# Count packs stored in three pieces, and DRAM rows of sums and tables ordered by partition, in a four-layer graph network kernel

**Profile.** The page is one execution under the profiler, slowest core; times in us unless marked ns, Lnnn a source line. Parts: engine busy times, 40 slices in busy tenths (PEclk is TensorE's granted clock), DMA queues, the critical chain, the costliest instruction groups (busy, mean ns, idle before and its releaser), DMA issues. The chain is left out here.

```text
span 8317.9 us, 134079 instructions
## 1 busy us (share of the span) xinstructions
PE 5061.5 (61%) x32092; PEld 3584.8 (43%) x32093; DVE 3892.7 (47%) x17797; ACT 1913.4 (23%) x5420; POOL 5494.2 (66%) x4518
## 2 busy tenths in 40 slices
PE   0566565565666656337758746911875874775885
PEld 0455454454544444214434445810443542443444
DVE  2766666566666656452232364325323325223324
ACT  1233333333334434231101001302110112000103
POOL 0677777777777767547757754166775774775773
PEclk5777878888888878669979967955997996997998
DMA  9566666666666666776644403723442543442542
GB/s 197 62 60 62 64 65 66 70 74 79 76 80 85 87 84 92 136 199 188 190 132 161 136 33 103 206 58 107 149 150 97 169 157 116 150 152 97 169 157 83
DMA packets 1061261, 956.18 MB, mean 115 GB/s; under 512 B 249108, under 2 KB 960379, under 8 KB 1060882
## 3 DMA queue, kind: packets, MB, share of 16 engines
q0 software_dynamic: 316896, 288.98, 23.1%
q1 hardware_dynamic: 386052, 491.25, 19.9%
q10 hardware_dynamic: 357934, 171.68, 10.8%
HBM read 606.42 MB, written 327.65 MB: 112 GB/s over the span
## 5 line engine op out<-in xcount | busy, mean ns | idle before, releaser
L760 POOL DMA_INDIRECT sums<-work,idx x1564 | 2476.6, 1583 | 987.7 <-issue 391.0
L727 POOL DMA_INDIRECT work<-table,src_t x2385 | 2438.4, 1022 | 940.3 <-issue 713.4
L1249 PE MATMUL pp<-shared 128*128 128x378 bf16 (+8 forms) x8820 | 1920.6, 372 | 528.2 <-DMA shared<-counts 220.0
L1249 PEld LDWEIGHTS pp<-shared 128*128 128x128 bf16 x8820 | 897.3, 102 | 1362.0 <-issue 558.4
L1233 PE MATMUL pp<-work 128*128 128x128 f32 x4770 | 739.5, 303 | 755.2 <-DMA work<-table,src_t 558.8
L1666 DVE TENSOR_TENSOR acc<-acc,pp 128x128 f32 x597 | 172.2, 288 | 2017.3 <-PE pp L1233 2015.9
L1233 PEld LDWEIGHTS pp<-work 128*128 128x128 f32 x4770 | 654.2, 208 | 945.5 <-DMA work<-table,src_t 717.6
L1149 PE MATMUL pp<-acc 128*128 128x130 f32 x3128 | 560.0, 334 | 513.8 <-ACT work L913 509.7
L977 ACT ACTIVATE shared<-shared 128x128 bf16<-128x128 f32 x588 | 180.5, 307 | 2424.6 <-DVE shared L1673 1591.6
L1149 PEld LDWEIGHTS pp<-acc 128*128 128x128 f32 x3128 | 490.0, 238 | 532.6 <-issue 532.5
L913 ACT ACTIVATE work<-pp 128x520 f32<-128x520 f32 x391 | 236.2, 604 | 1581.3 <-DMA sums<-work,idx 1559.7
(11 more groups left out here) (303 smaller groups left out, 7015.3 us busy)
## 6 DMA issues: line engine op xcount, KB each, us to landing
shared<-counts SPq DMA_DIRECT2D x84, 661.5 KB
work<-table,src_t POOLq DMA_INDIRECT x2385
shared<-counts SPq DMA_DIRECT2D x42, 882.0 KB
shared<-counts SPq DMA_DIRECT2D x42, 840.0 KB
shared<-counts SPq DMA_DIRECT2D x42, 798.0 KB
shared<-counts SPq DMA_DIRECT2D x42, 787.5 KB
shared<-counts SPq DMA_DIRECT2D x42, 756.0 KB
shared<-counts SPq DMA_DIRECT2D x42, 735.0 KB
```

Of the source, the lines that this page charges most:

```text
L727: pool.indirect_dma_start(out=msg[:, i % SLOTS, k, :], out_offset=None, in_=table, in_offset=bass.IndirectOffsetOnAxis(ap=src_t[:, at:at + ...
L760: pool.indirect_dma_start(out=sums0[k], out_offset=bass.IndirectOffsetOnAxis(ap=picked, axis=0), in_=rows, in_offset=None, bounds_check=NP ...
L1249: i = pe.matmul(bank[c][:, 0:COLS[n]].rearrange("p (k w) -> p k w", w=PACK * w), x3[:, b % 2, h, part3, :], ring[:, q % RING, 0:TB * COLS[ ...
```

**Starting point.**

| what | us |
|---|---|
| median of 3 runs | 8317.99 (8314.03 to 8325.55) |
| profiled execution, its own time | 8319.56 |
| its span, first to last instruction | 8317.9 |
| its mean granted TensorE clock | 0.811 |
| start, to the first scatter | 0 to 242 |
| layer 0 loop | 242 to 3470 |
| readback of the sums | 3472 to 3572 |
| layers 1 to 3 | 3572 to 8318 |

**Task.**

```python
x = _layernorm(x + _L0_gnn_ref(x, src, dst, edge_weight), axis=-1)
x = _layernorm(x + _L1_gnn_ref(x, src, dst, ...), axis=-1)   # graph convolution, mixture of 64 experts, batch norm
x = _layernorm(x + _L2_gnn_ref(x, src, dst), axis=-1)        # sum over in-edges and own row, scaled by degrees
x = _layernorm(x + _L3_gnn_ref(x, edge_index, ...), axis=-1) # sum over in-edges, two-layer perceptron
```

```python
gx = gamma * x_hyp
num = jax.ops.segment_sum(vals[:, None] * gx[cols], rows, num_segments=N_NODES)   # rows = src, cols = dst
den = jax.ops.segment_sum(vals * (gamma[:, 0] - 1.0)[cols], rows, num_segments=N_NODES)[:, None]
```

**Patch.**

1. **Packs in three pieces.** `keep_counts` stores nothing any more. A new `store_counts`, called in each group right after `keep_rows`, stores batches 0 to 4, 5 to 9 and 10 to 13 of the pack before (640, 640 and 512 of its 1792 DMA pieces) in the three groups that follow the pack. A stage buffer is written again when all three have landed. `spans` now writes out the first six groups of each of the ten widths, since there the pack before has another width.
2. **Sums by partition.** The row of a node in `sums0[k]` becomes (n % 128) * 98 + n // 128 for the scatter; the zero fill runs over 99 rows for each partition as 33 runs of 1560 bytes from a new constant `blank`, one DMA for each sum; SP issues its two before the first `store0`. The readback gets 3640 bytes in a run. (`table0` keeps its order.)
3. **Tables by partition.** `tables[1..3]` are stored and read in the same order, in runs of 3584 bytes; `src_t` is overwritten with the new row numbers at the end of layer 0.
4. **DVE.** Two more operations over 1564 columns in the preparation, one more after the loop.

```diff
+PIECES = ((0, 5), (5, 10), (10, NB))
+        blank = part(shared, 10820, (3 * T0W,))
-        r_in, ROWS0 = packed, 16 * DTURNS
+        r_in, ROWS0 = packed, len(PIECES) * 16 * DTURNS
         def spans(eng, body):
-            for s in range(SLOTS):
-                body(s, s, 0, 0)
             for n in range(len(SPANS)):
-                with eng.Fori(max(1, T0[n]), T0[n + 1]) as turn:
+                for s in range(SLOTS):
+                    body(T0[n] * SLOTS + s, s, T0[n], n, n if s >= PACK else n - 1)
+                with eng.Fori(T0[n] + 1, T0[n + 1]) as turn:
                     for s in range(SLOTS):
-                        body(turn * SLOTS + s, s, turn, n)
+                        body(turn * SLOTS + s, s, turn, n, n)
...
-            def clear_sums0(b, s, turn):
-                for k in range(KC // 2, KC):
-                    sp.dma_start(sums0[k].rearrange("(t p) d -> p t d", p=P)[:, tiles(b), :],
-                                 zeros[:, :].unsqueeze(1).to_broadcast([P, TB, T0W])).then_inc(sums_zero, 16)
...
+                sp.dma_start(sums0[k].rearrange("(p t) d -> p (t d)", p=P).rearrange("p (n m) -> p n m", m=3 * T0W),
+                             blank.unsqueeze(1).to_broadcast([P, (NT + 1) // 3, 3 * T0W])).then_inc(sums_zero, 16)
-            batches(sp, store0, clear_sums0, lags=(0, 0))
+            batches(sp, store0)
...
-                    sp.dma_start(parts0[:, s, k, :, :], sums0[k].rearrange("(t p) d -> p t d", p=P)[:, tiles(b), :])\
+                    sp.dma_start(parts0[:, s, k, :, :], sums0[k][0:NPAD, :].rearrange("(p t) d -> p t d", p=P)[:, tiles(b), :])\
...
-                view = tables[layer].rearrange("(t p) d -> p t d", p=P)
+                view = tables[layer].rearrange("(p t) d -> p t d", p=P)
...
-                if place == PACK - 1:
-                    size = TB * PACK * w
-                    act.wait_ge(evicted, u * SLICES + (EVICTED0 + SLICES))
-                    act.dma_start(counts_of[n].rearrange("b p c -> p b c")[:, :, ds(turn * (2 * size) + (buf - 2 * T0[n]) * size, size)],
-                                  stage[:, buf, 0:PACK * NT * w].rearrange("p (b c) -> p b c", b=NB)).then_inc(packed[buf], 16)
+            def store_counts(u, s, turn, n):
+                buf, place = 1 - s // PACK, s % PACK
+                size, nth = TB * PACK * WIDTH[n], (turn - buf) * 2 + buf
+                b0, b1 = PIECES[place]
+                if place == 0:
+                    act.wait_ge(evicted, u * SLICES + EVICTED0)
+                act.dma_start(counts_of[n].rearrange("b p c -> p b c")[:, b0:b1, ds(nth * size - 2 * T0[n] * size, size)],
+                              stage[:, buf, 0:NB * size].rearrange("p (b c) -> p b c", b=NB)[:, b0:b1, :]).then_inc(packed[buf], 16)
...
                 keep_rows(s % 3).then_inc(rows_ready, 1)
+                if stored is not None and stored >= 0:
+                    store_counts(g, s, turn, stored)
                 if n is not None:
                     keep_counts(g, s, turn, n)
...
-            dve.tensor_scalar(less_dump, src_t[:, :], col[:, 6:7], None, ALU.subtract).then_inc(bits_ready, 1)
+            dve.tensor_scalar(dst_n, bits_hi, 1.0 / P, None, ALU.mult).then_inc(bits_ready, 1)
+            dve.scalar_tensor_tensor(dst_n, bits_lo, float(NT), dst_n, ALU.mult, ALU.add).then_inc(bits_ready, 1)
+            dve.tensor_scalar(less_dump, dst_n, col[:, 6:7], None, ALU.subtract).then_inc(bits_ready, 1)
...
+            dve.tensor_scalar(src_t[:, :], less_dump, col[:, 6:7], None, ALU.add)
```

More of the change, by code:

```diff
@@ L183, in program @@
         key = part(shared, at0 + wide + 2 * P, (2 * NU,))
-        assert at0 + wide + 2 * P + 2 * NU <= 11392 and 4000 + wide <= 6192
+        assert at0 + wide + 2 * P + 2 * NU <= 10820 and 4000 + wide <= 6192
         iota_c = part(work, 2066, (wide,), f16)
@@ L421, in spans @@
         def spans(eng, body):
-            for s in range(SLOTS):
-                body(s, s, 0, 0)
             for n in range(len(SPANS)):
-                with eng.Fori(max(1, T0[n]), T0[n + 1]) as turn:
+                for s in range(SLOTS):
+                    body(T0[n] * SLOTS + s, s, T0[n], n, n if s >= PACK else n - 1)
+                with eng.Fori(T0[n] + 1, T0[n + 1]) as turn:
                     for s in range(SLOTS):
-                        body(turn * SLOTS + s, s, turn, n)
+                        body(turn * SLOTS + s, s, turn, n, n)
             for g in range(NU, NG):
-                body(g, g % SLOTS, g // SLOTS, None)
+                s = g % SLOTS
+                body(g, s, g // SLOTS, None, len(SPANS) - 1 if g < NU + PACK else None)
         def marks(n, j):
@@ L592, in _ @@
             for n in range(2):
-                sp.wait_ge(packed[n], 16 * DTURNS)
+                sp.wait_ge(packed[n], len(PIECES) * 16 * DTURNS)
             batches(sp, load_sums)
@@ L659, in store3 @@
                 sp.wait_ge(x_ready, 2 * NB + b + 1)
-                sp.dma_start(tables[3].rearrange("(t p) d -> p t d", p=P)[:, tiles(b), :],
+                sp.dma_start(tables[3].rearrange("(p t) d -> p t d", p=P)[:, tiles(b), :],
                              X[:, tiles(b), :]).then_inc(tab_stored[s], 16)
@@ L667, in load_rows @@
                 sp.dma_start(slot[:, s, :, :],
-                             tables[3].rearrange("(t p) d -> p t d", p=P)[:, tiles(b), :]).then_inc(r_in[s], 16)
+                             tables[3].rearrange("(p t) d -> p t d", p=P)[:, tiles(b), :]).then_inc(r_in[s], 16)
             for s in range(2):
@@ L685, in _ @@
             pool.memset(zeros[:, :], 0.0).then_inc(pool_const, 1)
+            pool.memset(blank, 0.0).then_inc(pool_const, 1)
             pool.memset(ident[:, :], 0.0).then_inc(consts_made, 1)
@@ L784, in scatter_extra @@
                 pool.sem_inc(z_done, 1)
-            pool.wait_ge(sums_zero, 16 * (KC // 2) * (NB + 2))
+            pool.wait_ge(sums_zero, 16 * KC)
             rounds(pool, scatter)
@@ L885, in _ @@
             act.wait_ge(x_pad, 1)
-            act.wait_ge(pool_const, 1)
+            act.wait_ge(pool_const, 2)
             for k in range(KC // 2):
-                act.dma_start(sums0[k].rearrange("(t p) d -> p t d", p=P),
-                              zeros[:, :].unsqueeze(1).to_broadcast([P, NT + 1, T0W])).then_inc(sums_zero, 16)
+                act.dma_start(sums0[k].rearrange("(p t) d -> p (t d)", p=P).rearrange("p (n m) -> p n m", m=3 * T0W),
+                              blank.unsqueeze(1).to_broadcast([P, (NT + 1) // 3, 3 * T0W])).then_inc(sums_zero, 16)
             def squares(b, s, turn):
@@ L925, in keep_counts @@
                 if place == 0:
-                    after(act, packed[buf], 16 * turn)
+                    after(act, packed[buf], len(PIECES) * 16 * turn)
                 for j in range(NS[n]):
@@ L932, in keep_counts, with rows_by_source @@
                                    ACT.Copy).then_inc(evicted, marks(n, j))
[L933 to L939 removed]
+            def store_counts(u, s, turn, n):
[6 more added lines that the diff above has]
+                              stage[:, buf, 0:NB * size].rearrange("p (b c) -> p b c", b=NB)[:, b0:b1, :]).then_inc(packed[buf], 16)
+            def rows_by_source(g, s, turn, n, stored):
                 if there(g + 1):
@@ L1189, in count_units, with products0 @@
                     i.then_inc(sliced, marks(n, j))
-            def products0(g, s, turn, n):
+            def products0(g, s, turn, n, stored):
                 next_of = lambda n: ((s + n) % SLOTS, turn + (s + n) // SLOTS)
@@ L1560, in _ @@
             dve.tensor_copy(edge_cols[:, 2, :], rel_t[:, :])
-            dve.tensor_scalar(less_dump, src_t[:, :], col[:, 6:7], None, ALU.subtract).then_inc(bits_ready, 1)
+            dve.tensor_scalar(dst_n, bits_hi, 1.0 / P, None, ALU.mult).then_inc(bits_ready, 1)
             dve.wait_ge(bits_ready, 5)
+            dve.scalar_tensor_tensor(dst_n, bits_lo, float(NT), dst_n, ALU.mult, ALU.add).then_inc(bits_ready, 1)
+            dve.wait_ge(bits_ready, 6)
+            dve.tensor_scalar(less_dump, dst_n, col[:, 6:7], None, ALU.subtract).then_inc(bits_ready, 1)
+            dve.wait_ge(bits_ready, 7)
             def by_source(g, es):
@@ L1595, in unit_hots, with compare @@
                 i.then_inc(unit_hot, 1)
-            def compare(g, s, turn, n):
+            def compare(g, s, turn, n, stored):
                 if there(g + 1):
```

3 lines of the change are left out of this document (1 added, 2 removed).

**Effect.** The kernel now needs 3.9% less time.

The changed kernel takes 7993.2 us (median of 4 runs, 7988.3 to 7994.9), the kernel before beside it 8317.2: ratio 0.9614, 95% interval 0.9602 to 0.9626. The forecast was 8017, with a range of 7950 to 8150. The profiled execution took 7993.5 with a span of 7991.9, against 8319.6 and 8317.9.

The account below looks back on a forecast made before the run. POOL's scatters were taken to pace the layer 0 loop, delayed by pack stores. Loop -260, start -27, readback -14, tables -1 and `src_t` +1 sum to -301, giving 8017 us; range 7950 to 8150.

Parts of the forecast that it names:

- the 227 us of landing waits: Layer 0 loop: POOL's waits for the previous scatter's landing, beyond the usual 0.30 us each; all expected to go.
- the 48 + 31 + 19 us left over: Layer 0 loop above its floor: longer issues 48, waits for ACT's rows 31, scattered 19; a third (33 us) to go.
- the floor of 2902: Layer 0 loop: 391 groups of four scatters at 7.42 us a group, POOL issuing back to back, take 2902 us.
- the 3.7 us that pass unnoticed: Layer 0 loop: a scatter can land 3.7 us later than the usual 3.4 before the next one waits.
- the five rounds of two batches: Start: table batches after the first two, through two buffers, at 5.45 us a round, before the last rows.
- The slow bound: Start: with the fill still at 195 GB/s, ending at 185 us, the start changes by +19 instead of -27.
- ACT's hold: Start: ACT's 38.46 us behind a full queue, costed at nothing as long as the fill ends last.
- Readback and tables: After the loop: readback batches at 5.4 us instead of 6.4, -14; tables -1; the `src_t` operation +1.
- Late groups bound elsewhere: Rival, layer 0 loop: ACT, DVE and PE bound late groups, 8.0 us instead of 7.6; total 8100; chance 0.14.
- No gain from longer runs: Rival, start and readback: fill stays at 195 GB/s, readback batch at 6.4 us; total 8077; chance 0.10.
- Another cause of the landing waits: Rival, layer 0 loop: the four scatters hold each other up, so pieces change nothing; total 8277; chance 0.05.
- Slower: Rival, layer 0 loop: 4.2 us is each store's fixed cost, so every piece stalls a scatter; total 8405; chance 0.08.

Follow-up runs that it names:

- whole pack, later: Changed kernel with each whole pack in one store of 1792 DMA pieces, right behind the next group's row copy; 8280.5 us, ratio 0.9953.
- long runs: Changed kernel with each whole pack in one store of 128 pieces, ordered by partition in DRAM; only its loop is to be read, 2947.4 us.
- the changed kernel again: The changed kernel unaltered, run once more beside the fill experiments; 8002.9 us, ratio 0.9615.
- order alone: Changed kernel with whole packs stored at the end of the third group, as in the kernel before; 8298.9 us, ratio 0.9974.
- halves: Changed kernel with each pack in two stores of 896 DMA pieces, in the first two of three groups; 8017.1 us, ratio 0.9637.
- pieces alone: Kernel before with only the packs stored in three pieces, rows of sums and tables in their old order; 8039.9 us, ratio 0.966.
- one fill first: Changed kernel with one of SP's two fills ahead of the table stores, one behind, and ACT's two behind its Tanh; 7968.4 us, ratio 0.9576.
- the two short fills: Changed kernel with the zero fill in 520-byte pieces: by partition 8073.3 us, ratio 0.97; in the old order, by tile, 8042.1 us, ratio 0.9662.
- table first: Changed kernel with SP's two fills issued behind its table stores; 7981.4 us, ratio 0.9591.

**Why the prediction was right.**

*The loop.* Mechanism right, size off by 23 us. Of the 227 us of landing waits all but 3 went, as put, and the 256 more issues on ACT cost nothing, as put. Of the 48 + 31 + 19 us left over, a third was to go; 3225.6 - 2942.6 = 283 went in all, so 56 of these 98. What remains above the floor of 2902 is 2942.6 + 1.6 - 2902 = 42 us, and the long issues alone are 1564 x (1.577 - 1.551) = 41 of it. So the mis-sized term is the 31 us of waits for ACT and the 19 of scattered rest, which went nearly whole. The waits for ACT were the stalls under another name, wholly and not "partly". In the trace of before, POOL waits over 0.4 us for ACT 13 times, and each time ACT itself had just waited for scatters to land; the longest of them:

```profile
3000.69 0.60 ACT L913 ACTIVATE work<-pp 128x520 f32<-128x520 f32 x1 [11.09 <-DMA sums<-work,idx]
...
3001.36 1.55 POOL L760 DMA_INDIRECT sums<-work,idx  x1 [7.23 <-ACT work L913]
```

In whole pack, later, the waits for ACT are gone, and the waits for landings are 254 us, near the 227 + 31 = 258 of before. That the scattered rest hung on the stalls too is a reading: it went with the cut. The long issues stayed, as said.

*One pack store's price.* The forecast split it into 4.2 us that go with 1792 pieces and 2.04 us for each MB. Both parts are borne out: at the same bytes the landings of whole pack, later, and long runs differ by 4.0 to 4.5 us, and those of long runs grow by 2.1 us over about 1 MB. With 128 pieces the bytes nearly always stay under the 3.7 us that pass unnoticed, so the waits alone don't show them (81.7 - 258 x 0.30 = 4 us). The estimate of 1.8 to 2.6 us for 640 pieces was high, on the safe side: the landings give 0.7 to 1.4.

*The start.* Right in sum (-25.4 for -27) and nearly right in its steps, in part by luck: the rate is 317 GB/s for 290, so the long wait ends at 139.5 for 144, but the five rounds of two batches behind it take 6.2 us each (the first rows of a round begin at 139.5 and, the last, at 170.4) where 5.45 were put, so that the two errors nearly cancel and the last rows end at 175.0 for 173. The sum holds beyond this one pair of traces. Five more executions have the changed start (the changed kernel again, order alone, whole pack later, halves, long runs), with the first scatter at 226.3 to 229.9; pieces alone has the old start, with 252.0. Like against like the start is 22 to 26 us shorter. The slow bound was added up wrongly: a fill that ends at 185 puts the last rows at 185 + 32 = 217, 14 after the 203 of before, and with the two operations +17, not +19. That ACT's hold is not on this path held, with the order of the fills as it is; once the fill is moved, as in one fill first, it is worth having away.

*Readback and tables.* -13.4 for -14 + 1, at 5.39 us a batch for 5.4. Order alone repeats it (-12.4); no run sets the length of the runs apart from their order here. The last stage gave -4.2 for -1. This can't be put to the tables: among eleven executions with other starts and other loops this stage took 4649 to 4665 us, pieces alone 4655.9 with the tables in their old order, order alone 4653.3, one fill first 4664.6. A few microseconds there are below what one profile tells.

*The rivals.* Late groups bound elsewhere: only a little true. The last 48 of the 384 groups with counts take 7.81 us each, the first 48 take 7.46 (from the starts of the scatters), and the difference is mostly in the four issues (1.62 for 1.55 us each), not in waits for ACT or PE. No gain from longer runs: refuted for the fill by the two short fills. Another cause of the landing waits: refuted, since pieces alone removes them. Slower, by a fixed price of each store: refuted by three stores for each pack with 0.31 us behind a landing.

*Slips in the working.* The late scatter of the earlier trace rows begins 10.6 us after its store, not 9.6 (3356.76 less 3346.20), and 8017 less 60 is 7957, not 7950. Neither changes the argument.

**What to carry to other kernels.**

Where an indirect DMA sets the pace and another queue's store now and then delays it, count the pieces of that store first and its bytes second (here about 4 us of landing for 1664 pieces and 2 for 1 MB): cut it, or lay its destination out in long runs, until its delay fits into the slack between two uses of the same buffer. Where a wait seems to have another cause, here those for ACT, ask what that engine itself had waited for just before. When a long fill shares a queue with something needed early, ask of each later DMA of that queue what it stands behind: moving the fill behind the table put the window loads behind the fill.

**What the runs showed of the hardware.**

- The time in which the packs' packets held the engines fell from 14.2% (whole pack, later) to 9.2% (changed) by the cut, at 30736 and 33120 packets in 400 us. On 16 engines that is 0.142 x 16 x 400 / 30736 = 30 ns for a packet, and 18 after the cut.
- Runs of 520 bytes written by partition reach 162 to 169 GB/s, by tile 189 to 219, and 1560 bytes 297 to 320. The lower value by partition was not expected and its cause is open.
- An engine can be held while it issues a large fill: SP 37.1 us for two in the changed kernel and 15.2 in table first, ACT 0.7 for its first and 26.5 for its second. SP's single fill ahead of the table in one fill first took 0.6.
- The same program's first scatter came at 216.9 and at 226.3. In the second execution ACT issued its fill at 37.6, and SP, which waits for its small number stores before it loads the numbers again, went on at 62.3 and came to its own fill at 64.8; in the first ACT's fill came at 42.9, and SP went on at 47.6 and came to its fill at 50.5. All thirteen traces go the same way: where ACT's fill was issued by 38 us (nine of them), SP went on at 57.7 to 65.7, where it came later (four), at 46.0 to 47.6. That the small transfers are late because they stand beside the fill is a reading. Differences of 10 us in the start alone say nothing of an edit.
